# First mixture: reciprocal deviations two units earlier in GpSimd's order, router logits one and router ranks two units later in TensorE's

**Profiler page.** The page is one execution under the profiler, slowest core; times in us unless marked ns, Lnnn a source line. Parts: engine busy times, 40 slices in busy tenths (PEclk is TensorE's granted clock), DMA queues, the critical chain, the costliest instruction groups (busy, mean ns, idle before and its releaser), DMA issues. The chain is left out here.

```text
span 1165.0 us, 18192 instructions
## 1 busy us (share of the span) xinstructions
PE 999.9 (86%) x5032; PEld 417.6 (36%) x5032; DVE 877.3 (75%) x1814; ACT 772.1 (66%) x1460; POOL 587.8 (50%) x613
## 2 busy tenths in 40 slices
PE   4699999898989899968999999999999986888870
PEld 3123333333333332213444444444444333545540
DVE  5698988898989899948776767776776684665554
ACT  1066767676767677757877877787877644777751
POOL 5523332333323222235659687886868750465665
PEclk9999999999999999989999999999999985999995
DMA  2452826040404030469968776776777316122236
GB/s 60 82 115 77 192 80 129 8 91 13 84 13 82 19 69 8 117 211 261 228 180 224 205 218 162 227 204 188 196 214 203 106 62 246 32 68 79 59 101 229
DMA packets 102372, 149.72 MB, mean 129 GB/s; under 512 B 18216, under 2 KB 72088, under 8 KB 101838
## 3 DMA queue, kind: packets, MB, share of 16 engines
q1 hardware_dynamic: 95470, 139.65, 45.2%
q0 software_dynamic: 6272, 8.94, 2.6%
q10 hardware_dynamic: 544, 0.13, 0.2%
HBM read 109.44 MB, written 40.04 MB: 128 GB/s over the span
## 5 line engine op out<-in xcount | busy, mean ns | idle before, releaser
L766 ACT ACTIVATE a_probs<-a_score 128x512 f32<-128x512 f32 x512 | 293.1, 597 | 126.3 <-PE a_score L847 119.7
L944 DVE TENSOR_REDUCE a_mx<-a_mxps 128x2 f32<-128x1024 f32 x256 | 306.1, 1212 | 38.3 <-PE a_mxps L838 37.5
L1558 POOL TENSOR_TENSOR m_hidl<-m_hid,m_hidh 128x512 f16<-128x512 f32 x203 | 235.3, 1170 | 101.1 <-ACT m_hidh L1621 94.0
L1627 ACT ACTIVATE m_h<-m_h 128x512 f32<-128x512 f32 (+1 forms) x264 | 153.5, 582 | 48.4 <-PE m_h L1735 45.8
L1830 DVE TENSOR_TENSOR m_hid<-m_h,p_gates 128x512 f32<-128x512 f32 x196 | 134.0, 686 | 67.2 <-ACT m_h L1627 60.3
L1621 ACT ACTIVATE m_hidh<-m_hid 128x512 f16<-128x512 f32 x203 | 126.1, 621 | 31.3 <-DVE m_hid L1830 23.3
L859 PE MATMUL a_ops<-a_probs,a_vst 128*32 128x512 f32 x1024 | 136.4, 605 | 0.8 <-ACT a_probs L766 0.8
L2125 POOL DMA_INDIRECT t_picked<-e_yrow,p_rows x77 | 76.8, 997 | 81.0 <-DVE e_yrow L2260 59.8
L1713 PE MATMUL m_y<-m_hidh,p_wdh 128*128 128x512 f16 (+1 forms) x264 | 100.4, 380 | 13.5 <-POOL m_hidl L1558 12.3
L2271 DVE SCALAR_TENSOR_TENSOR e_hidl<-e_h,e_hidh 128x468 f16<-128x468 f32 (+1 forms) x96 | 57.8, 602 | 63.4 <-ACT e_hidh L2141 39.5
L847 PE MATMUL a_score<-a_qstack,a_kstack 128*128 128x512 f16 x256 | 96.9, 384 | 8.6 <-ACT a_probs L766 7.0
(11 more groups left out here) (291 smaller groups left out, 1908.2 us busy)
## 6 DMA issues: line engine op xcount, KB each, us to landing
p_gates<-t_cw SPq DMA_DIRECT2D x256, 256.0 KB
t_slots<-p_blank SPq DMA_DIRECT2D x8, 723.9 KB
p_rows<-t_slots SPq DMA_DIRECT2D x7, 723.9 KB
t_qparts<-a_qparts SPq DMA_DIRECT2D x32, 128.0 KB
t_picked<-p_blank SPq DMA_DIRECT2D x8, 512.0 KB
p_raw<-up SPq DMA_DIRECT2D x8, 512.0 KB, 5.1
p_raw<-down SPq DMA_DIRECT2D x8, 512.0 KB, 5.5
a_xin<-x SPq DMA_DIRECT2D x8, 256.0 KB, 3.7
```

Source lines behind the costliest of these rows:

```text
L766: act.activation(probs[:, kt % 2, g, :], score[:, g % 2, :], ACT.Exp, scale=SCALE / (QS * QS)).then_inc(exp_done, 1)
L944: dve.tensor_reduce(mx[ahead % 2][:, j // 2, g:g + 2], mxps[:, j % 2, :, :], AX.X, ALU.max).then_inc(mx_done, 1)
L1558: pool.tensor_tensor(hidl[0:r0, k % r, :], hid[0:r0, k % r, :], hidh[0:r0, k % r, :], ALU.subtract).then_inc(lo_done[0], 1)
L1627: act.activation(h, h, ACT.Silu, scale=1.0 / WS).then_inc(silu_done, 1)
```

**Timings so far.**

| what | value |
|---|---|
| time, median of 3 | 1159.47 us (1157.5 to 1160.23) |
| profiled execution, span | 1165.0 us (its time is not listed apart from the span) |
| busy over the span: PE, DVE, ACT, POOL | 86%, 75%, 66%, 50% |
| busy in 560 to 935 us (375 us, the first mixture's stages): PE, DVE, ACT, POOL | 351.0, 268.1, 285.6, 281.1 us |
| granted TensorE clock, in each stretch of 560 to 935 us | 1.00 of full speed |

**Task.**

```python
x = L0_attn_x                                   # 8 x 512 x 128
xn = _layernorm(x)
s = _L0_attn_ref(xn, ...)                       # attention, 16 heads
g = _silu(_L0_ffn_ref(xn, ...))                 # first mixture: 64 experts, all computed, weighted by cw
x = x + s * g
xn = _layernorm(x)                              # (x - m) / sqrt(v + eps): the "reciprocal deviation" is 1/sqrt(v + eps)
s = _L1_attn_ref(xn, ...)                       # recurrent cell: gates f i o z, scan along the 512 tokens, layer norm, tanh
g = _silu(_L1_ffn_ref(xn, ...))                 # second mixture: 8 experts, top 2, capacity
x = x + s * g

# in _L1_ffn_ref:
logits = xf @ router_w.T
k_probs, k_idx = jax.lax.top_k(jax.nn.softmax(logits), K)
rank = (cumsum(onehot, axis=0) - 1)[flat_e]     # place of a token in the list of its expert
keep = rank < capacity
```

**Modification.** Four numbers in the tables of places: the logits go from unit 14 to 15 and the ranks from 22 to 24 in TensorE's list; the reciprocal deviations of the layer norm go from unit 8 to 6 in GpSimd's list, and "crstd" (those of the recurrent cell) from 25 to 23. Since the ranks now come after the transposes "cT" (unit 23), the two take each other's PSUM bank in stages 1, 3 and 5. VectorE's statistics stay after its unit 7, its normalisation after unit 10, its share (which the ranks wait for) after unit 21 and its slots (which wait for the ranks) after unit 24.

```diff
-PE_AT = {"prodT": 6, "xnT": 13, "logits": 14, "f": 15, "i": 16, "z": 17, "o": 18, "rank": 22, "cT": 23,
+PE_AT = {"prodT": 6, "xnT": 13, "logits": 15, "f": 15, "i": 16, "z": 17, "o": 18, "rank": 24, "cT": 23,
          "nT": 30, "sR": 33}
 ACT_AT = {"g": 3, "x1": 8, "xnT": 13, "f": 15, "i": 16, "z": 17, "o": 18, "share": 19, "nT": 30, "sR": 34}
 DVE_AT = {"prod": 4, "xadd": 6, "stats": 7, "norm": 10, "top0": 15, "lin_f": 16, "top1": 18,
           "iz": 19, "scan": 20, "share": 21, "slots": 24, "cstats": 24, "caggr": 25, "cnorm": 27, "s1": 31}
-POOL_AT = {"rstd": 8, "crstd": 25}
+POOL_AT = {"rstd": 6, "crstd": 23}
```

**Effect.** Faster: a run takes 0.72% less time than it did.

The changed kernel takes 1148.74 us (median of 4, 1148.06 to 1152.75) against 1158.7 us for the kernel before, timed beside it; ratio 0.9928, interval 0.9907 to 0.9949. By the ratio that is about 8 us less (8.3); the medians lie 10.0 us apart.

A forecast was written before the change was run, and what follows sets the result against it. The prediction took TensorE to bound the first mixture, so only its stalls could be won: 9 us won at ranks and logits less about 2 us for the layer norm's deviations is 7 us, so 1152.5 us, range 1147.5 to 1157.5 us.

The forecast's parts named there:

- TensorE bounds the mixture, so a stall there moves the end one for one: First mixture, 560 to 935 us: TensorE is busy 351 of 375 us, so only its stalls can be won.
- Ranks and logits win 9 us: TensorE's waits in the first mixture go: 5.3 us in six ahead of the ranks, 3.8 us in seven ahead of the logits.
- The layer norm's deviations at GpSimd's unit 6 are a trade that costs about half a microsecond in a full stage, 2 us in all: Late low parts stall TensorE 1.5 us, about 1 us returns at the transposes; less lost in recurrent stages, nothing in the first.
- The recurrent cell's deviations change nothing that TensorE waits for: GpSimd's list, stages with the recurrent cell: moving the cell's deviations was claimed to leave TensorE's waits unchanged.
- The swapped banks change nothing: PSUM banks exchanged between ranks and cT in stages 1, 3 and 5: claimed to change nothing that TensorE waits for.
- the total of 7 us: Whole kernel: 9 us won less about 2 us lost over seven stages, giving 1152.5 us.
- The rival: Posed with the experiments, no chance given: VectorE's 13.3 us of waiting for deviations held the stages; other stalls are only passed on.

**Why the prediction was right, and where its sum was off.**

The main cause of the measured gain is the ranks' move from unit 22 to 24 in TensorE's order. Before, TensorE reached the ranks (the matmul L1776) before VectorE had written m_selh, which they multiply (L1975), and stood. With that one number changed the kernel takes 1149.16 us against 1156.76 us (ratio 0.9931), and TensorE's first mixture, from the second stage's first up matmul to the last, is 7.78 us shorter; the whole change makes it 7.86 us shorter. The rest of the change nearly cancels: logits and ranks together win 12.96 us, and GpSimd's two moves take 5.10 us of it back. The stall in one stage before, and the ranks of the same stage with the change:

```profile
757.47 0.38 PE L1715 MATMUL m_y<-m_hidl,p_wdh 128*128 128x512 f16 x1
...
758.51 0.17 DVE L1975 TENSOR_TENSOR m_selh<-m_picks,m_m 128x32 bf16<-128x32 f32 x1
...
758.79 0.18 PE L1776 MATMUL m_m<-m_selh,m_earlier 128*128 128x32 bf16 x1 [0.94 <-issue]
```

```profile
753.94 0.18 DVE L1975 TENSOR_TENSOR m_selh<-m_picks,m_m 128x32 bf16<-128x32 f32 x1
...
755.49 0.38 PE L1715 MATMUL m_y<-m_hidl,p_wdh 128*128 128x512 f16 x1
...
755.71 0.18 PE L1776 MATMUL m_m<-m_selh,m_earlier 128*128 128x32 bf16 x1
```

The first is the kernel before: L1776 starts 1.32 us after the matmul ahead of it, where matmuls otherwise follow each other every 0.215 us, and 0.11 us after VectorE's m_selh is done. The profile puts six of the seven such waits down to "issue" and one to m_selh; the times show that all seven end just behind it. The second is the changed kernel: m_selh is there 1.6 us before the ranks, and L1776 follows the matmul ahead of it after 0.22 us.

- **"TensorE bounds the mixture, so a stall there moves the end one for one": right.** TensorE's first mixture became 7.86 us shorter, the kernel about 8 us (0.9928 of 1158.7 us).
- **"Ranks and logits win 9 us": the mechanism was right, the size too small.** With the two moved and nothing else TensorE's first mixture was 12.96 us shorter and the kernel took 1144.72 us against 1157.81 us (ratio 0.9882). The 9 us were the idle times that the waits list. But a matmul is listed as 0.38 us long while the next can start 0.215 us after it, so each listed idle time leaves out about 0.16 us of lost time: 0.94 us listed ahead of the ranks were 1.32 - 0.215 = 1.10 us lost. And the seventh stall of the ranks stood in a row of its own, 0.8 us behind another releaser, which the sum left out. Listed, that makes 5.3 + 0.8 + 3.8 = 9.9 us, and with 0.165 us for each of the 14 stalls 12.2 us. The last 0.8 us are not attributed to a wait.
- **"The layer norm's deviations at GpSimd's unit 6 are a trade that costs about half a microsecond in a full stage, 2 us in all": right in kind, too small in size.** Beside the moved ranks and logits they cost the first mixture 2.99 us (347.89 us with them at 6, 344.90 us with them at 8): 0.7 us in each of the three full stages between, where half was forecast, and 1.3 us in the last one, with 0.1 to 0.3 us won in each of the three with the recurrent cell. That is read from one trace of each kernel; the intervals of their ratios overlap. The two stalls for late low parts were named beforehand, 1.5 us forecast and 1.6 us measured in a stage. What was not seen is that this move alone is a small gain, 2.56 us and 1155.03 us against 1156.76 us (ratio 0.9985), because it also ends the logits' wait; the sum had put that wait down to the logits' move alone.
- **"The recurrent cell's deviations change nothing that TensorE waits for": wrong.** After its unit 23 GpSimd waits for moments that VectorE makes after its unit 25, 2.20 us in each of the three stages with the cell, and four low parts queue behind it. TensorE stands 1.83 us for one. With the cell's deviations put back to unit 25 and the rest of the change kept, TensorE's first mixture was 2.11 us shorter (347.89 against 350.00 us), and the kernel took 1145.81 us against 1156.76 us (ratio 0.9907). That ratio's interval overlaps that of the whole change, so the 2.11 us rest on the traces. Both positions were in the tables; the step wasn't checked because VectorE's wait for the cell's deviations looked like the only wait involved.
- **"The swapped banks change nothing": nothing speaks against it.** The ranks' move alone, which brings the swap with it, shows no new wait of TensorE in the mixture. No run separates the swap from the move.

So the total of 7 us was close by luck, because two errors nearly cancelled: 4 us too little won (12.96 against 9), 3.1 us too little lost (5.10 against 2).

The rival, that VectorE's waiting for the deviations held the stages, falls. The listed 13.3 us vanished with the deviations moved alone and 2.56 us were won; in the fastest kernel measured (ranks and logits moved alone), VectorE waits 1.74 us for them in a full stage. About 0.9 us of that reaches TensorE, at the transposes; the rest VectorE catches up. GpSimd, which had next to no idle time there, does not catch up: the two late low parts cost TensorE 1.6 us.

The Trainium skill, "Trainium Architecture — The Big Picture", section "Inside one NeuronCore", says that every engine has an instruction stream and program counter of its own and that the engines meet only through semaphores. The traces agree: GpSimd stood 2.20 us until VectorE's moments were there, while TensorE ran on until it came to a low part that GpSimd had not yet made, though that part had nothing to do with the moments. The "GPSIMD Engine Reference" of the Trainium skill, section "Elementwise — side-by-side cycle accounting", measures a two-input elementwise operation on GpSimd at 1.96 times VectorE's time. Here a low part is 1.17 us on GpSimd and 0.68 us on VectorE, 1.7 times, with other shapes and types.

What stays open: why unit 3 of the stages behind those with the cell is shorter by 0.4 to 0.55 us with the cell's deviations early. The traces show TensorE's wait for a GpSimd low part gone there (0.54 us listed before in one such stage, 0.20 us for another engine after), but no run isolates it. Open too is whether the early deviations cost anything over the whole kernel: the first mixture is 2.99 us longer with them, but in the one traced execution of each kernel the experts are 1.9 us shorter (178.1 against 180.0 us).

**What to carry to other kernels.**

An in-order engine should reach a piece of work when its inputs are ready and not before. Put the consumer behind the producer's place plus the lag between the two engines; two units later cost the ranks' reader nothing here. Moving work forward on an engine that has no slack delays everything behind it, so ask first whose wait it ends: 13.3 us of waiting on VectorE were worth 2.6 us, 3.8 listed us on TensorE were worth 5.4. And compare the positions in every table before moving, with the lag between the engines: GpSimd's piece at 23 that needs VectorE's result from 25 waited 2.20 us, and the one at 6 that needs a result from 7 waited 0.43 us in a full stage. Gains of two moves that end the same wait don't add up.

**What was not expected of the hardware.**

- The reciprocal deviation of 128x4 numbers (a power) takes 1.04 us on GpSimd, almost as long as the subtraction of 128x512 (1.17 us); the addition of a constant to as many numbers takes 0.23 us. It is the length of this small piece that makes its place matter.
- The idle time that the profile lists ahead of a matmul is less than what was lost, by 0.38 - 0.215 = 0.165 us each, because the listed end of a pipelined matmul lies behind the time at which the next could start.
